# Root of the front stage moved from GpSimd to ScalarE and VectorE, and the aggregate's loads issued tile by tile

## The edit

The addition of epsilon and the power -1/2 leave GpSimd; ScalarE takes a square root with epsilon as its bias, and VectorE the reciprocal. `agg` is loaded by 49 loads of 256 KB, two in each turn of ScalarE's loop from its first turn on, in place of seven ahead of the loop.

```diff
-        sc = Es.sb("sc_e", [P, 1])
+        sc = Es.two("sc_e", [P, 1])
-        f_rs = flow("f_rs4", 2)
+        f_rs = flow("f_rs4")
+        f_dev = flow("f_dev4")
-        AGG_LOADS = 7
+        AGG_LOADS = 2
 # sync
-                e.wait_ge(s_agg, 16 * AGG_LOADS)
+                e.wait_ge(s_agg, 16 * TILES)
 # gpsimd
-                def root(t, s):
-                    e.wait_ge(f_mv.sem, f_mv.after(t))
-                    e.wait_ge(f_u.sem, f_u.freed(t))
-                    e.wait_ge(f_rs.sem, f_rs.after(t - 1))
-                    e.tensor_tensor(sc[:, :], mv[s][:, 1:2], eps_c, ALU.add).then_inc(f_rs.sem, 1)
-                    e.wait_ge(f_rs.sem, f_rs.after(t, 1))
-                    e.tensor_tensor(rs[s][:, :], sc[:, :], mhalf, ALU.pow).then_inc(f_rs.sem, 1)
...
-                stages(e, SCAT_LAST, (0, scatter), (-EARLY_TURNS, root_of_front))
+                stages(e, SCAT_LAST, (0, scatter))
 # scalar
-                for i in range(AGG_LOADS):
-                    n = TILES // AGG_LOADS
-                    e.dma_start(agg[:, i * n * D:(i + 1) * n * D].rearrange("p (t d) -> p t d", d=D),
-                                self_d[i * n * P:(i + 1) * n * P, :].rearrange("(t p) d -> p t d", p=P))\
-                        .then_inc(s_agg, 16)
...
-                stages(e, FRONT, (1, high_u), (1, gelu), (4, high_q), (1, high_hidden))
+                def deviation(t, s):
+                    e.wait_ge(f_mv.sem, f_mv.after(t))
+                    e.wait_ge(f_rs.sem, f_rs.freed(t))
+                    e.activation(sc[s][:, :], mv[s][:, 1:2], ACT.Sqrt, bias=eps_c).then_inc(f_dev.sem, 1)
+
+                def load_agg(t, s):
+                    for u in (AGG_LOADS * t + i for i in range(AGG_LOADS)):
+                        if not (isinstance(u, int) and u >= TILES):
+                            e.dma_start(agg[:, bass.ds(u * D, D)], tile_rows(self_d, u)).then_inc(s_agg, 16)
+
+                stages(e, FRONT, (1, high_u), (1, load_agg), (1, gelu), (4, high_q), (1, high_hidden), (3, deviation))
 # vector
+                def root(t, s):
+                    e.wait_ge(f_dev.sem, f_dev.after(t))
+                    e.wait_ge(f_u.sem, f_u.freed(t))
+                    e.reciprocal(rs[s][:, :], sc[s][:, :]).then_inc(f_rs.sem, 1)
+
-                stages(e, FRONT, (1, low_u), (1, sum_up), (3, xn_with_bias), (3, y_statistics), (1, bias), (5, scaled_q),
+                stages(e, FRONT, (1, low_u), (1, sum_up), (2, root), (3, xn_with_bias), (3, y_statistics), (1, bias), (5, scaled_q),
                        (2, normal), (4, low_q), (0, mixed), (1, low_hidden))
```

More of the change, by code:

```diff
@@ L237, in gps_layer_kernel @@
         STEPS = 6
-        EARLY_TURNS = SCAT_LAST - FRONT
-        assert EARLY_TURNS > 0 and EARLY_TURNS % 2 == 0 and FUSED * STEPS < ETILES // GRP
+        assert FUSED * STEPS < ETILES // GRP
         assert SCAT_E * SCAT_LAST == SCAT * (SCAT_TURNS - SCAT_A - SCAT_B - SCAT_C)
@@ L1267, in gps_layer_kernel @@
         f_xm = flow("f_xm")
-        flows = [f_slot, scat, x_in, xn_in, qs_in, xm_out, f_qs, f_tq, f_qh, f_ql, f_po, f_xnb, f_y, f_st, f_mv, f_rs, f_u,
+        flows = [f_slot, scat, x_in, xn_in, qs_in, xm_out, f_qs, f_tq, f_qh, f_ql, f_po, f_xnb, f_y, f_st, f_mv, f_dev, f_rs, f_u,
                  f_tu, f_uh, f_ul, f_ph, f_hb, f_hg, f_th, f_hh, f_hl, f_pf, f_sum, f_xm]
-        AGG_LOADS = 7
-        assert TILES % AGG_LOADS == 0
+        AGG_LOADS = 2
+        assert AGG_LOADS * (FRONT - 1) >= TILES
         with nc.Block() as block:
@@ L1314, in _ @@
                                        SCAT * (SCAT_A + SCAT_B + SCAT_C), scat, f_slot)
-                def root(t, s):
-                    e.wait_ge(f_mv.sem, f_mv.after(t))
-                    e.wait_ge(f_u.sem, f_u.freed(t))
-                    e.wait_ge(f_rs.sem, f_rs.after(t - 1))
-                    e.tensor_tensor(sc[:, :], mv[s][:, 1:2], eps_c, ALU.add).then_inc(f_rs.sem, 1)
-                    e.wait_ge(f_rs.sem, f_rs.after(t, 1))
-                    e.tensor_tensor(rs[s][:, :], sc[:, :], mhalf, ALU.pow).then_inc(f_rs.sem, 1)
-                def root_of_front(t, s):
-                    if not isinstance(t, int) or t < FRONT:
-                        root(t, s)
-                stages(e, SCAT_LAST, (0, scatter), (-EARLY_TURNS, root_of_front))
+                stages(e, SCAT_LAST, (0, scatter))
                 for s in range(2):
```

## The computation

```python
def _layernorm(x, g, b):
    m = jnp.mean(x, axis=-1, keepdims=True)
    v = jnp.mean(jnp.square(x - m), axis=-1, keepdims=True)
    return (x - m) / jnp.sqrt(v + LN_EPS) * g + b
...
x = x + sa                              # sa: the attention's output
h = _layernorm(x, g2, be2)
h = jax.nn.gelu(h @ W1 + b1, approximate=False) @ W2 + b2
return x + h
```

## Where the time went without the edit

| | before |
|---|---|
| time, median of 3 runs (lowest to highest) | 3326.57 us (3321.10 to 3329.28) |
| the profiled execution, and its span | 3322.64 us, 3320.1 us |
| busy in the span: PE, DVE, ACT, POOL | 85%, 68%, 21%, 66% |
| front stage: 1200 to 1230 us, what the DMA moved | 373 to 388 GB/s |
| front stage: `mv_e` of the first and the last tile | 1242.5 and 1440.6 us |
| front stage, 1280 to 1320 us: PE, DVE, ACT, POOL busy | 37.33, 32.40, 17.11, 31.01 of 40 us |
| `agg <- self_d`: loads, KB each | 7, 1792 |
| RECIPROCAL of 128x8 on VectorE at 1172.54 us | 0.21 us |
| the last store's wait: `XMe` L1490 on the DMA `xm_d`, 1230 to 1450 us | 21.0 us in 20 times |

### Profiler output for the unedited kernel

One profiled execution on the slowest core, in us unless ns is written; L12 is line 12 of the kernel. 1 busy time (PEld: TensorE's weight loads), 2 busy tenths in 40 slices (PEclk: granted clock), 3 DMA queues, 4 the chain that ended last, 5 costly groups with the idle time before them and its releaser, 6 DMA issues. The chain is left out here.

```text
span 3320.1 us, 49498 instructions
## 1 busy us (share of the span) xinstructions
PE 2809.4 (85%) x11444; PEld 1850.7 (56%) x11445; DVE 2262.2 (68%) x3685; ACT 682.4 (21%) x1191; POOL 2177.2 (66%) x2636
## 2 busy tenths in 40 slices
PE   4869999989978938968888888888888696799898
PEld 1438888745566727744334333433433594577687
DVE  9945555466577527857777777777777798566566
ACT  1013333211111103311010010101001362233233
POOL 0047777688888877757777777777777443565565
PEclk9979999999989969989999999999999656899999
DMA  2414444365656453447777677767777883576554
GB/s 102 132 51 154 150 151 153 129 231 180 233 194 236 164 203 122 131 140 224 214 221 219 210 222 218 221 212 220 218 214 201 226 287 96 189 258 224 169 194 146
DMA packets 283792, 619.17 MB, mean 186 GB/s; under 512 B 57670, under 2 KB 62799, under 8 KB 283624
## 3 DMA queue, kind: packets, MB, share of 16 engines
q0 software_dynamic: 120416, 316.67, 31.8%
q1 hardware_dynamic: 135656, 249.51, 22.1%
q10 hardware_dynamic: 27552, 51.39, 4.3%
HBM read 461.65 MB, written 161.39 MB: 188 GB/s over the span
## 5 line engine op out<-in xcount | busy, mean ns | idle before, releaser
L212 POOL DMA_INDIRECT rec_d<-rec,to x782 | 884.1, 1131 | 229.5 <-issue 226.6
L1607 POOL DMA_INDIRECT gathered<-y_d,from x834 | 795.5, 954 | 234.0 <-issue 212.4
L1628 PE MATMUL PA<-gathered,onehot 128*128 128x512 f32 x1668 | 822.4, 626 | 81.7 <-DMA gathered<-y_d,from 72.8
L1723 DVE TENSOR_TENSOR agg<-agg,PA 128x512 f32 x834 | 572.3, 686 | 217.7 <-PE PA L1628 118.2
L1628 PEld LDWEIGHTS PA<-gathered,onehot 128*128 128x128 f32 x1668 | 299.6, 196 | 513.9 <-issue 270.2
L1710 DVE TENSOR_TENSOR onehot<-PC,row_f 128x768 f32<-128x768 f32 x139 | 132.3, 952 | 72.3 <-PE PA L1628 72.3
L2448 DVE TENSOR_TENSOR ZLm<-PTZm,ZHm 128x512 fp32r<-128x512 f32 x112 | 77.5, 692 | 151.7 <-ACT ZHm L2426 151.7
L206 POOL COPY to<-place_i 128x17 int32 (+3 forms) x72 | 17.8, 247 | 197.1 <-DVE place_i L607 172.0
L2381 PE MATMUL PHm<-e_hi,ZHm 128*128 x448 | 137.8, 308 | 5.2 <-DVE ZLm L2448 4.2
L2345 POOL DMA_INDIRECT ZX<-zx_d,from_m x112 | 109.9, 981 | 28.2 <-issue 19.5
L2381 PE MATMUL PHm<-e_hi,ZLm 128*128 x448 | 126.3, 282 | 0.0
(11 more groups left out here) (451 smaller groups left out, 6633.8 us busy)
## 6 DMA issues: line engine op xcount, KB each, us to landing
Qc<-q_d SPq DMA_DIRECT2D x14, 1792.0 KB, 10.8
Kc<-k_d SPq DMA_DIRECT2D x14, 1792.0 KB, 10.6
gathered<-y_d,from POOLq DMA_INDIRECT x834, 3.7
xn_d<-XN SPq DMA_DIRECT2D x49, 256.0 KB
q_d<-Q SPq DMA_DIRECT2D x49, 256.0 KB, 2.0
k_d<-K SPq DMA_DIRECT2D x49, 256.0 KB
v_d<-V SPq DMA_DIRECT2D x49, 256.0 KB, 2.0
XNc<-xn_d ACTq DMA_DIRECT2D x49, 256.0 KB
```

The source lines that it names most:

```text
L212: e.indirect_dma_start(dest, bass.IndirectOffsetOnAxis(to[s][0:rows, j:j + 1], 0), rec[s][0:rows, 2 * j:2 * j + 2], None).then_inc(scat.se ...
L1607: e.indirect_dma_start(gathered[s][j][:, :], None, y_d, bass.IndirectOffsetOnAxis(from8[s][:, j:j + 1], 0))\
L1628: e.matmul(PA[j][:, :], onehot[s][:, j, :], gathered[s][j][:, :], start=True, stop=True)\
L1723: e.tensor_tensor(rows, rows, PA[j][:, :], ALU.add).then_inc(f_add.sem, 1)
```

## On the chip

Slower: a run takes 1.4% more time than it did.

The kernel became slower: 3373.32 us (median of four runs, 3364.86 to 3377.15) against 3325.12 us for the kernel before on the same chip (3321.10 to 3329.28), a ratio of 1.0142 with a 95% interval of 1.0130 to 1.0154. The profiled execution has a span of 3369.5 us, 49.4 us more than before.

What follows compares the result with a forecast made beforehand. Late small loads bound the front stage's start, VectorE's loop and its wait for the store the turn, about 7.85 us. Saving 14.5 us less 3.5 gave 11 us, 3315.5 us; predicted 3316 us, 8 in 10 between 3306 and 3328.

Steps and rivals of the forecast that it cites:

- the sum: Whole kernel: 14.5 us saved at the front stage's start less 3.5 us in its turns gives 11 us, 3315.5 us.
- the aggregate's two loads are issued behind that, too late to hold this store: Front stage's turn: ScalarE issues both loads after the high half, near 1309.3 us, so the store landing at 1310.16 is not delayed.
- The start: Front stage's start: small loads land 9 us sooner, first transposes come 11.5 us behind the biases, 14 to 15 us saved.
- The root in the turn: Front stage's turns: VectorE's reciprocal adds 0.1 to 0.2 us each, 2 to 5 us over 24; ScalarE's root fits before the store lands.
- one gap in its turn: Front stage's steady turn: VectorE's only gap is a tile's first sum waiting for the store of two tiles back, 2.25 us.
- The prediction's way to slower: Front stage's turns: ScalarE's high half 1.2 us later than counted in 24 turns loses 29 us, 3344 us; slower by over 0.3%: 0.11.

## Looking back

### Why the prediction was wrong

**What made the kernel slower.** The change made the kernel 48 us slower, 3373.3 against 3325.1 us, by two things. The larger is VectorE's instruction fetch (its program is brought in by DMA) in the next stage, whose code is unchanged: the reciprocals put 15 more instructions ahead of that stage's loop, and in every turn VectorE's next instruction then came about 1.7 us late at the 11th record behind the loop's start, 36.6 us in all, in a stage that grew by 35.9 us. Fifteen memsets added to the kernel before, and nothing else, made that stage 37 us longer and the kernel 30 us slower (3353.4 us). With 69 memsets added to the changed kernel the instruction fetches in that loop ended, the stage fell from 1162 to 1081 us and the kernel to 3290.1 us. The other is the moment at which ScalarE issues the two loads of a turn: the front stage's turns grew from 198.1 to 227.5 us. Without these loads they took 196.2 us, and with the same loads issued by SyncE behind the store 198.6 us (kernel 3331.9 us). Against these two stand the start of the front stage, 16.2 us shorter, and its entry 5.1 us sooner.

**The step that failed first: the sum had no term for the stage behind.** The prediction added up the front stage alone, 14.5 us saved less 3.5 us, and took all other stages as fixed without a reason. The stage behind grew by 35.9 us, more than the whole of what the front stage was to save.

**The step that failed in the turn: "the aggregate's two loads are issued behind that, too late to hold this store".** "That" is the high half of the normalized rows, which ScalarE makes behind the square root and ahead of the loads; the prediction took the order of the program for the order of issue and put the loads at nothing in the turn; the turns grew by 29.4 us, and not by the 3.5 us of its sum. A load is issued while activations ahead of it in the program still stand behind a table load: in one turn the first load was issued at 1302.45, when TensorE's transposes for the high half had ended (1302.09), but ahead of the square root (1302.99), of the high half (1303.19) and of the store (1302.75). In 17 of 20 turns a load went ahead of the store. In the turn shown the store's data left behind the first load's, 2.2 us after its issue. Between 1255 and 1440 us VectorE waited 32.8 us for the store; with the root moved and the aggregate loaded ahead of the loop, as in the kernel before, it was 6.9 us.

**The start: right.** The prediction had 14.5 us saved, because the seven large loads held up the small ones and kept ScalarE issuing. From SyncE's first load to the first row statistics it measured 16.2 us less, 27.1 against 43.3 us, and the first transposes came 11.4 us behind the biases, predicted 11.5. With the root moved but the seven large loads kept it was 43.0 us, and with the new loads alone 28.0 us.

**The root in the turn: right in kind, but its 3.5 us did not appear.** The reciprocal takes 0.156 us, within the 0.1 to 0.2 us predicted, and the square root and its table load hide in the wait for the store. With the root moved and the seven loads kept, the turns took 196.2 us against 198.1. One reading was incomplete: VectorE has not one gap in its turn. In the kernel before it waited 12.7 us, in 11 of the turns between 1255 and 1440 us, for ScalarE's high half, besides 19.0 us for the store. With the root moved and the seven loads kept it waited 23.8 and 6.9 us: one wait grew by what the other lost. The prediction's way to slower, a high half so late that 29 us are lost, did not occur in that size; the 29 us of the turn came by the store.

The stage was also entered 5.1 us sooner. All kernels in which GpSimd has no root show this (1192.5 to 1194.2 us against 1197.2 to 1199.2 in the others); why stays open.

### What to carry to other kernels

When a stage whose code did not change takes longer, look at the engine's records at its loop's head: a hole in which not even register instructions run, at the same instruction in every turn, was instruction fetch here, and a few idle instructions ahead of the loop put it to the test. A long loop can win much by its place: here 69 memsets were worth 83 us to the changed kernel, which then took 33 us less than the kernel before on the same chip. And the place of a load in a program did not fix when it was issued: ScalarE's loads went ahead of activations that stand before them, and ahead of the store; put loads that nobody waits for behind the transfer on which a loop turns, in the queue of an engine that is idle there.

### What the hardware showed that was not expected

In the stage behind the front stage, VectorE's loop of 316 records a turn was fetched again in every turn, in five packets of 8192 bytes, in the kernel before too: 3.6 us of each turn of some 48 us went at the branch alone, and the profile named TensorE as the cause. Moved by 69 instructions the loop caused no such packet between 1600 and 2400 us. Where the limit lies can't be read from three places alone. An untried sum: SyncE's loads and the 69 memsets together would, if the parts add, give about 3331.9 less 75 us (1156.2 to 1081.4 in the fused stage), some 3257 us; that is an estimate and was not run.
